# Attention tail on eight cores: two products per query block for the denominators, their parts summed on VectorE onto an eps kept in PSUM, and a changed order of the third query block

**Profiler page.** How to read it: one execution, slowest core, us unless ns; L and a number is a source line. 1 busy time by engine, 2 the same in 40 slices (tenths; PEclk the granted TensorE clock), 3 DMA queues, 4 the chain that set the end, 5 groups by cost and what they waited for, 6 DMA issues and landing times.

```text
span 189.0 us, 10776 instructions; the slowest of 8 cores (188.4 to 189.0 us)
## 1 busy us (share of the span) xinstructions
PE 176.1 (93%) x4410; PEld 155.2 (82%) x4402; DVE 136.3 (72%) x835; ACT 107.6 (57%) x391; POOL 99.9 (53%) x346
## 2 busy tenths in 40 slices
PE   7989999999999999899999999999999999999910
PEld 2879999999898989799999998999999767965300
DVE  6656667677787877766767678778777679777871
ACT  4335675745777778534344443446454889875640
POOL 7436786948666744244444444444444319677252
PEclk9996999999999999969999999999999999999985
DMA  3333311300000000000000000030303100000007
GB/s 87 110 85 89 83 66 41 100 12 3 5 3 3 5 7 3 3 3 5 3 3 3 5 3 3 5 87 20 77 20 85 32 0 3 0 2 3 0 0 222
DMA packets 4641, 6.13 MB, mean 32 GB/s; under 512 B 944, under 2 KB 3376, under 8 KB 4592
## 3 DMA queue, kind: packets, MB, share of 16 engines
q1 hardware_dynamic: 4160, 4.86, 9.6%
q10 hardware_dynamic: 432, 0.59, 1.2%
HBM read 3.02 MB, written 1.05 MB: 22 GB/s over the span
## 4 chain that ended last, share of the span: by engine, by line
PE 88%; DVE 4%; issue 2%; DMA 2%; POOL 1%; ACT 1%; POOLq 0%; DVEq 0%
PE bank L579 22%; PE bank L608 16%; PE bank L618 13%; PE bank L595 13%; PE bank L575 9%; PE bank L756 3%; PE bank L837 2%; PE bank L727 2%; PE bank L745 2%; DMA image<-x 2%; PE bank L822 1%; PE bank L571 1%; PE bank L808 1%; PE bank L636 1%; PE bank L800 1%
## 5 line engine op out<-in xcount | busy, mean ns | idle before, releaser
L440 POOL TENSOR_TENSOR rest_ring<-image,high_ring 128x32 f32<-128x32 f32 x187 | 46.2, 247 | 48.0 <-DVE high_ring L893 45.6
L608 PE MATMUL bank<-down_ring,w_low 128*128 128x32 f16 x1260 | 69.6, 177 | 0.2 <-ACT down_ring L1160 0.2
L1160 ACT ACTIVATE down_ring<-high_ring 128x32 f16<-128x32 f16 x189 | 43.1, 228 | 45.5 <-DVE high_ring L893 40.7
L900 DVE SCALAR_TENSOR_TENSOR low_ring<-bank,rest_ring 128x32 f16<-128x32 f32 x187 | 35.9, 192 | 28.8 <-PE bank L618 22.0
L575 PE MATMUL bank<-warm 128*128 128x128 f16 x257 | 55.4, 219 | 0.0
L608 PEld LDWEIGHTS bank<-down_ring,w_low 128*128 128x128 f16 x1260 | 49.5, 96 | 0.4 <-DVE high_ring L893 0.3
L595 PE MATMUL bank<-high_ring,w_high 128*128 128x30 f16 x756 | 47.6, 177 | 0.0
L618 PE MATMUL bank<-low_ring,w_high 128*128 128x30 f16 x756 | 47.5, 177 | 0.0
L595 PEld LDWEIGHTS bank<-high_ring,w_high 128*128 128x128 f16 x756 | 32.5, 96 | 4.8 <-issue 1.4
L893 DVE SCALAR_TENSOR_TENSOR high_ring<-bank,image 128x32 f16<-128x32 f32 x187 | 34.8, 186 | 1.2 <-PE bank L595 0.9
L579 PE MATMUL bank<-high_ring,w_high 128*128 128x32 f16 x189 | 33.5, 177 | 1.9 <-issue 0.9
(11 more groups left out here) (154 smaller groups left out, 279.7 us busy)
## 6 DMA issues: line engine op xcount, KB each, us to landing
wts<-conv_w SPq DMA_DIRECT2D x3, 320.0 KB, 4.6
image<-x SPq DMA_DIRECT2D x2, 384.0 KB, 3.5
out<-rows SPq DMA_DIRECT2D x2, 256.0 KB, 3.1
out<-rows ACTq DMA_DIRECT2D x2, 256.0 KB, 3.3
low_high<-high_rows SPq DMA_DIRECT2D x6, 64.0 KB, 2.4
low_high<-low_rows SPq DMA_DIRECT2D x6, 64.0 KB, 2.5
high_ones<-high_rows SPq DMA_DIRECT2D x6, 64.0 KB, 2.0
rows_cst<-places SPq DMA_DIRECT2D x1, 256.0 KB, 3.7
```

What stands on the lines that cost most here:

```text
L440: nc.gpsimd.tensor_tensor(rest_ring[:, step_of(k, s) % RING, :], source_row(k, s), high_of(k, s), ALU.subtract)\
L608: nc.tensor.matmul(convolved(k, s)[:, to], w_low[:, k, d, :], down_of(*before_step(k, s))[:, of], start=False, stop=False, skip_group_chec ...
L900: nc.vector.scalar_tensor_tensor(out=low_of(k, s), in0=convolved(k, s), scalar=0.0, in1=rest_ring[:, step_of(k, s) % RING, :], op0=ALU.max ...
L1160: act.activation(down_of(k, s), high_of(k, s), ACT.Copy, scale=1.0 / LOW_SCALE).then_inc(down_ready, 1)
```

**Old kernel.**

| what | before |
|---|---|
| time, median of 3 | 191.25 us |
| profiled execution, its time / its span | 190.85 us / 189.0 us |
| spans of the 8 cores | 188.4 to 189.0 us |
| PE busy | 176.1 us (93%) |
| DVE busy | 136.3 us (72%) |
| ACT busy | 107.6 us (57%) |
| POOL busy | 99.9 us (53%) |
| granted TensorE clock, 164 to 180 us | 1.00 of full speed |
| busy in 164.00 to 168.64 us | PE 4.52, DVE 2.66, ACT 3.63, POOL 4.10 us |
| busy in 168.64 to 172.50 us | PE 3.71, DVE 3.12, ACT 2.60, POOL 2.85 us |

**Reference program.**

```python
# x: (8, 64, 64, 64)
for K in (k_td, k_dt, k_lr, k_rl):            # four scans, 63 steps each
    new = cur + relu(row_conv(prev, K))       # 9 taps, 64 -> 64 channels
# then linear attention, HEADS = 4, DIM_HEAD = 32, 4096 tokens
q, k, v = split(conv1x1(group_norm(x), w_qkv))
q = elu(q) + 1.0
k = elu(k) + 1.0
k_sum = k.sum(axis=2)
kv = einsum('bhnd,bhne->bhde', k, v)
qk_sum = einsum('bhnd,bhd->bhn', q, k_sum)
out = einsum('bhnd,bhde->bhne', q, kv) / (qk_sum[..., None] + 1e-6)
out = group_norm(conv1x1(out, w_out)) + residual
```

**Modification.** The key sums' high and low parts stand side by side in one tile of 8 columns. Per 128 tokens the high part of the queries is multiplied by both at once, and the low part by the high sums, into 8 and 4 columns: 16 products for a block in place of 24. The PSUM columns are filled with eps/2 by VectorE beforehand, and VectorE sums the two halves (`denominator_sums`); ScalarE's `denominators_ready` goes. The scale moves into the identity that turns the reciprocals. ScalarE makes all high parts, and VectorE makes the low part of unit 3, between the third queries and the key sums. The third queries are projected ahead of the gatherings of key blocks 1 and 2; the denominators of the third block come ahead of the first reciprocals' turn, and one 512-column filler product (`keep_busy`) of two is left there, none later.

```diff
-GATHERED_AFTER = {(KEYS, 1): 0, (QUERIES, 1): PAIRED, (KEYS, 2): 1, (QUERIES, 2): 2}
+GATHERED_AFTER = {(KEYS, 1): (0,), (QUERIES, 1): (PAIRED,), (QUERIES, 2): (1, 2)}
-HIGH_BY_POOL = 5
+LOW_BY_DVE = 3
@@ TensorE
             def denominators(i):
                 pe.wait_ge(sums_ready, 3)
-                pe.wait_ge(q_low_ready, 2 * i + 2)
+                pe.wait_ge(eps_written, i + 1)
+                pe.wait_ge(q_low_ready, 2 * i + 2 - (2 * i + 1 >= LOW_BY_DVE))
+                if 2 * i + 1 >= LOW_BY_DVE:
+                    pe.wait_ge(q_low_by_dve, 1)
...
-                    for of, by in ((q_high, sums_high), (q_high, sums_low), (q_low, sums_high)):
-                        last = nc.tensor.matmul(den_ps[i][:, n * SUM_COLUMNS:(n + 1) * SUM_COLUMNS], of[:, u, here], by[:, :],
...
+                    nc.tensor.matmul(den_ps[i][:, to[0]], q_high[:, u, here], sums_parts[:, :], start=False, stop=False,
+                                     skip_group_check=True)
+                    last = nc.tensor.matmul(den_ps[i][:, to[1]], q_low[:, u, here], sums_parts[:, 0:HEADS],
+                                            start=False, stop=True, skip_group_check=True)
...
             denominators(0)
             denominators(1)
+            denominators(2)
             reciprocals_turned(0)
             turn_sums()
-            keep_busy(2, z_ps[1])
+            keep_busy(1, z_ps[1])
             reciprocals_back(0)
+            reciprocals_back(1)
             reciprocals_turned(1)
-            reciprocals_back(1)
             mixed()
-            denominators(2)
             reciprocals_back(2)
             reciprocals_back(3)
+            reciprocals_turned(2)
             output(0)
-            reciprocals_turned(2)
             denominators(3)
-            keep_busy(1, z_ps[1])
             reciprocals_back(4)
             reciprocals_back(5)
+            output(1)
             reciprocals_turned(3)
-            output(1)
             reciprocals_back(6)
             reciprocals_back(7)
@@ VectorE
+            def low_of_queries(u):
+                dve.wait_ge(q_high_ready, u + 1)
+                nc.vector.tensor_tensor(q_low[:, u, :], qp[:, u, :], q_high[:, u, :], ALU.subtract).then_inc(q_low_by_dve, 1)
+
+            def eps_halves(i):
+                if i == 1:
+                    dve.wait_ge(fold_norm_ready, 2)
+                else:
+                    dve.wait_ge(elu_done, {0: projection_of(KEYS, 2, 0), 2: 2 * UNITS - 2, 3: 2 * UNITS - 1}[i] + 1)
+                nc.vector.memset(den_ps[i][:, 0:PAIR * SUM_COLUMNS], EPS_ATTN * QK * QK * SUM / 2).then_inc(eps_written, 1)
+
+            def denominator_sums(i):
+                dve.wait_ge(den_done, i + 1)
+                parts = den_ps[i][:, 0:PAIR * SUM_COLUMNS].rearrange("p (n t h) -> p n h t", n=PAIR, t=2)
+                nc.vector.tensor_reduce(den[:, i], parts, mybir.AxisListType.X, ALU.add).then_inc(den_summed, 1)
...
                     if (what, i, d) == (QUERIES, GROUPS_OF - 1, 0):
+                        eps_halves(2)
+                        denominator_sums(0)
                         reciprocal(0)
+                if (what, i) == (KEYS, 2):
+                    for n in range(2):
+                        eps_halves(n)
...
                 if (what, i) == (QUERIES, 2):
+                    low_of_queries(LOW_BY_DVE)
                     key_sums()
+            eps_halves(3)
+            denominator_sums(1)
             reciprocal_low(0)
             reciprocal(1)
+            denominator_sums(2)
             normalised(0)
+            reciprocal(2)
+            normalised(1)
             reciprocal_low(1)
-            normalised(1)
             normalised(2)
-            reciprocal(2)
+            reciprocal_low(2)
             output_stats(0)
-            reciprocal_low(2)
+            normalised(4)
+            denominator_sums(3)
             reciprocal(3)
-            normalised(4)
+            output_stats(1)
             reciprocal_low(3)
-            output_stats(1)
@@ ScalarE
-            high_of_queries(2, 0)
+            for d in range(2):
+                high_of_queries(2, d)
             act.wait_ge(sums_ready, 2)
             act.activation(gathered[:, :], gather_ps[:, 0:AUG], ACT.Copy).then_inc(gather_ready, 1)
             exponential(QUERIES, 3, 0)
-            denominators_ready(0)
             exponential(QUERIES, 3, 1)
-            denominators_ready(1)
             reciprocal_high(0)
```

More of the change, by code:

```diff
@@ L60 @@
 AUG = C + 1
-SUM_COLUMNS = 32
+SUM_COLUMNS = 2 * HEADS
 EPS_GN, EPS_ATTN = 1e-5, 1e-6
@@ L175, in build @@
         to_rows = sb("to_rows", [2 * PAIR * HEADS, PAIR, P], F16)
-        den_eps = sb("den_eps", [P, 1])
+        ident_recip = sb("ident_recip", [P, P])
         halves_16 = sb("halves_16", [P, C], F16)
@@ L208, in build @@
         sum_heads = sb("sum_heads", [P, HEADS])
-        sums_high = sb("sums_high", [P, SUM_COLUMNS], F16)
-        sums_low = sb("sums_low", [P, SUM_COLUMNS], F16)
+        sums_parts = sb("sums_parts", [P, SUM_COLUMNS], F16)
         den = sb("den", [P, GROUPS_OF, PAIR, HEADS])
@@ L236, in build @@
         bias_ps = bank[4][0:1, 0:P], bank[6][0:1, 0:P]
-        sums_ps = bank[7][:, 0:HEADS]
+        sums_ps = bank[7][:, CHUNK - HEADS:]
         den_ps = bank[6:8] + bank[2:4]
@@ L271, in build @@
         q_high_ready, q_low_ready = sem("q_high_ready"), sem("q_low_ready")
-        q_high_by_pool = sem("q_high_by_pool")
+        q_low_by_dve = sem("q_low_by_dve")
         k_high_ready, k_low_ready = sem("k_high_ready"), sem("k_low_ready")
@@ L278, in build @@
         mix_done, mix_ready, sums_ready = sem("mix_done"), sem("mix_ready"), sem("sums_ready")
-        den_done, den_ready = sem("den_done"), sem("den_ready")
+        den_done, den_summed, eps_written = sem("den_done"), sem("den_summed"), sem("eps_written")
         recip_made, recip_turned = sem("recip_made"), sem("recip_turned")
@@ L462, in prepare_tail @@
                     nc.gpsimd.tensor_copy(ident_16[:, :], ident)
+                if s == 15:
+                    nc.gpsimd.tensor_scalar(ident_recip[:, :], ident, RECIP_LOW / DEN, None, ALU.mult)
                 if s == 10:
@@ L489, in _ @@
             nc.gpsimd.memset(minus_half[:], -0.5)
-            nc.gpsimd.memset(den_eps[:], EPS_ATTN * QK * QK * SUM * DEN / RECIP_LOW)
-            for sums_part in (sums_high, sums_low):
-                nc.gpsimd.memset(sums_part[:], 0.0)
             nc.gpsimd.memset(tok_parts[:, :, :, 2 * C:], 1.0)
@@ L516, in low_of_queries @@
             def low_of_queries(u):
[L518 to L525, removed]
+                pool.wait_ge(q_high_ready, u + 1)
                 nc.gpsimd.tensor_tensor(q_low[:, u, :], qp[:, u, :], q_high[:, u, :], ALU.subtract).then_inc(q_low_ready, 1)
@@ L543, in _ @@
             for u in range(UNITS):
-                low_of_queries(u)
+                if u != LOW_BY_DVE:
+                    low_of_queries(u)
             for n, u in enumerate(BY_POOL):
@@ L798, in denominators @@
                     u, here = 2 * i + n // CH, slice(n % CH * P, (n % CH + 1) * P)
-                    for of, by in ((q_high, sums_high), (q_high, sums_low), (q_low, sums_high)):
-                        last = nc.tensor.matmul(den_ps[i][:, n * SUM_COLUMNS:(n + 1) * SUM_COLUMNS], of[:, u, here], by[:, :],
-                                                start=of is q_high and by is sums_high, stop=of is q_low,
-                                                skip_group_check=True)
+                    to = slice(n * SUM_COLUMNS, (n + 1) * SUM_COLUMNS), slice(n * SUM_COLUMNS, n * SUM_COLUMNS + HEADS)
+                    nc.tensor.matmul(den_ps[i][:, to[0]], q_high[:, u, here], sums_parts[:, :], start=False, stop=False,
+                                     skip_group_check=True)
+                    last = nc.tensor.matmul(den_ps[i][:, to[1]], q_low[:, u, here], sums_parts[:, 0:HEADS],
+                                            start=False, stop=True, skip_group_check=True)
                 last.then_inc(den_done, 1)
@@ L807, in reciprocals_turned @@
                 pe.wait_ge(recip_made, i + 1)
-                nc.tensor.matmul(turned_ps(i), recip[:, i].rearrange("p n h -> p (n h)"), ident, start=True, stop=True,
+                nc.tensor.matmul(turned_ps(i), recip[:, i].rearrange("p n h -> p (n h)"), ident_recip[:, :], start=True, stop=True,
                                  skip_group_check=True).then_inc(recip_turned, 1)
@@ L846, in _ @@
                     queries(i)
[L847 to L851, removed]
+                for group in GATHERED_AFTER.get((what, i), ()):
+                    if group == PAIRED:
+                        gather_parts()
+                    else:
+                        gather(group)
                 if (what, i) == (QUERIES, 0):
@@ L1078, in key_sums @@
                 of = gather_ps[:, C:AUG]
```

(13 more changed lines are left out.)

**Forecast.** TensorE, almost always busy, was taken to run level with a loop through exponential, elu, reciprocal, turn and spread. First output 0.8 to 1.0 us late, about 0.6 us won back: +0.3 us, so 191.5 us, range 190.3 to 192.4 us.

**Outcome.** New time over old: 1.035, so slower.

| what | before | after |
|---|---|---|
| time, median of 4 runs each | 190.99 us | 197.70 us |
| ratio, 95% interval | | 1.035 [1.033, 1.0369] |
| profiled execution, its time / span of its slowest core | 190.85 / 189.0 us | 198.55 / 196.7 us |
| spans of the 8 cores | 188.4 to 189.0 us | 192.4 to 196.7 us |
| mean granted TensorE clock of the 8 cores | 0.966 to 0.987 | 0.901 to 0.953 |

The change made the kernel 6.7 us slower, where 0.3 us had been predicted. The place to look is the granted clock, the share of TensorE's full clock that it was given, by stretches.

The account below looks back on a forecast made before the run.

Parts of the forecast that it names:

- 0.9 us of denominators: On TensorE, four denominator blocks of 16 products, about 0.47 us each instead of 0.70, give back 0.9 us.
- 0.4 us of fillers: On TensorE, two filler products go, at some 0.2 us each.
- Its way to the other side: VectorE's slack absorbs the added pieces, TensorE's list alone sets the end: 190.0 us; faster by over 0.5% had chance 0.24.
- The forecast first reciprocal, 0.5 us late: On VectorE, the first reciprocal, at 168.34 us before, was expected near 168.85 us.
- 0.35 and 0.3 us: Delays ahead of the first reciprocal: key sums some 0.35 us later, then eps fill and sum, 0.1 and 0.2 us.
- The low part of one query unit: Unit 3's low part on VectorE runs to 166.85 us; key sums, startable at 166.50, and the exponential come 0.35 us later.
- The eps fill and the sum: On VectorE, one fill and one sum of halves ahead of the first reciprocal, estimated at 0.1 and 0.2 us.
- ScalarE's first denominator pass: First of four removed ScalarE passes of 0.29 us, said to lie in the way to the first reciprocal.
- The first output was put 0.8 to 1.0 us late: First spread about 0.5 us late; VectorE's queue, reciprocal 2 ahead of the second normalising product, makes the output 0.8 to 1.0 late.
- The term of winning back: After the first output, about 0.6 us is won back: third block's denominators already made, one filler less in the way.

**Why the prediction was wrong.**

**The main cause is TensorE's clock.** The changed kernel took 197.70 us against 190.99. TensorE ran out of work: in the slowest core's trace it waited 0.93 us ahead of the third denominators, and in all eight cores its granted clock fell from 1.00 to 0.50 (2.4 to 1.2 GHz) between about 168 and 173 us. A second wait, or hole, follows ahead of the third spread of the reciprocals, 0.79 us there. Most of the tail then ran at half clock: an output product took 1079 ns for 616. With filler products laid into both holes, the two removed ones put back and nothing else changed, all eight cores kept 1.00 up to 180 us and the time was 192.32 us, so that 5.4 of the 6.7 us were the clock.

**The step that failed: every duration was taken at full clock.** The prediction counted 0.9 us of denominators and 0.4 us of fillers as time given back by TensorE, set the longer waits of the other engines against it, and came to +0.3 us. It took the list of TensorE as the thing to shorten, and never asked what the clock would do once that list ran dry. The trace of the kernel before had the hint: 1.00 up to 180 us, with TensorE almost always busy, and 0.50 in every core by 185 us, once its products were done. Its way to the other side was a gain, 190.0 us; the slower one by clock wasn't in it, and its upper bound of 192.4 us had no room for it. The Trainium skill has the rule (page "TensorE: Matmul & The Clock Gate", section "What's actually happening"): the clock gate passes half or all of the pulses by how busy TensorE has lately been. The trace agrees: 0.50 and 1.00 are the levels seen, and in all eight cores of the changed kernel the fall came after the first hole.

**Which parts of the change empty TensorE.** Two groups of edits do, and each was enough without the hole of the other.
- Fewer products ahead of a later reciprocal. Two blocks of 16 products end about 0.4 us sooner than two of 24, while the eps fill and the sum on VectorE stand between the elu and the first reciprocal, which come 1.00 us apart instead of 0.63. With the tail's order of before on both engines the hole there was 1.02 us, the clock fell in all cores and the kernel took 195.08 us. With that order, a third product per 128 tokens (24 for a block) and the old fillers the hole was 0.61 us, the clock held in all cores of the profiled execution and the kernel took 191.75 us. The products and the fillers came back together there, so what each gave isn't known; in the changed kernel itself a third product alone left a hole of 0.54 us, and the clock fell all the same, in four cores before the second hole (197.33 us).
- The changed order of the third block. The third denominators no longer lie ahead of the third spread, and VectorE makes the low part that this spread waits for only behind the third reciprocal and the second normalising product. With the first hole filled alone TensorE still waited 1.32 us ahead of the third spread, three of eight cores lost the clock there for the rest of the outputs, and the kernel took 195.36 us. With the old order on both engines this hole was gone; which of the two moves opened it wasn't tried. The moved denominators also lengthen the first hole: they waited for GpSimd's low part of the queries, which ended 0.23 us after VectorE's eps fill, and the first turned reciprocals began 3.20 us after the start of the fourth queries for 2.83 with the old order.

The fillers taken away are not the cause by themselves: without them the kernel before took 190.73 us (0.9997 [0.9985, 1.0009]), and with them alone put back the changed kernel took 197.50 us, though four of eight cores then held the clock in the profiled execution. Nor are the query parts moved to VectorE and ScalarE: with them back on GpSimd and the old order it took 194.85 us, with a hole of 0.96 us.

**The sum of the queues was also too small: +0.3 us predicted, about +1.5 us at full clock.** The forecast first reciprocal, 0.5 us late, was right in size (0.43 us from the start of the fourth queries: 2.41 against 1.98), and partly by luck, for it was wrong in its parts, and its own terms, 0.35 and 0.3 us, add up to 0.65 and not 0.5. The low part of one query unit, moved to VectorE, was to delay the key sums by 0.35 us; they came only 0.11 us later (0.31 us after the fourth queries' first product for 0.20), and the elu behind them 0.06 us later. The eps fill and the sum took the rest, 0.37 us for the 0.3 estimated. ScalarE's first denominator pass, which the prediction saw in the way to the first reciprocal, wasn't: it ended at 168.25 us, while VectorE was at the elu until the reciprocal began at 168.28 us, so taking it away gave nothing there. The first output was put 0.8 to 1.0 us late; with both holes filled, at full clock, it came 1.39 us late. Of this 0.94 us, for the 0.6 forecast, was won back up to the second output, 0.45 us late. Then it was lost again: VectorE makes the fourth sum and reciprocal behind a normalising product, the turn could begin only at 177.74 us (11.03 us after the start of the fourth queries for 9.09 before), TensorE waited 0.76 us for their low part, and the last two outputs began 1.75 us late. The term of winning back has the wrong sign at the end, since VectorE's order for the fourth reciprocal was left out of it.

**What stayed right:** the saving in products is nearly of the size read; two blocks of 24 products take 0.4 us more than two of 16. What wasn't tried alone is the third queries ahead of the two gatherings. Up to the fourth queries they cost nothing that shows: these began at 165.45 to 166.49 us in the eight cores before, and at 165.23 to 166.71 us with both holes filled. Behind that their share stays open, as does that of the smaller query-part moves at full clock.

**What to carry to other kernels.**

When a change takes work from a TensorE that is nearly always busy, first find where the freed time shows up. If it comes off the end it is gain; if it opens a hole in front of a wait for another engine, it can cost the clock, and then everything behind it. Fill or avoid the hole before counting the saving, and look at the granted clock of every core, since the slowest one is the time: an execution in which four cores of eight held the clock still took 196.66 us. And when a wait is put down to one engine, look at what else the program waits for there.

**What the runs showed of the hardware.**

- Short holes are enough. With the old order and 16 products TensorE waited 1.01 to 1.02 us in every core and the clock fell in every core; with 24 products and the old fillers besides, the wait was 0.61 us, and the clock held in every core of the profiled execution. The length of the longest wait alone doesn't decide: with a third product in the changed kernel, two cores lost the clock after a single wait of 0.53 to 0.54 us. The same wait need not do it either: with the old fillers put back in the changed kernel, four cores kept the clock through both holes. I had not expected a wait of 1 us to matter. No threshold is read from this.
- The same work can go either way. With the first hole filled, in one execution, two cores with the same program and nearly the same busy time of TensorE (2.95 and 1.68 us of two stretches of 3 us, 2.94 and 1.68) parted: one stayed at 1.00, the other fell and took 193.3 us for 189.0. The same page of the Trainium skill, "TensorE: Matmul & The Clock Gate", in the section "What's actually happening", says that the window over which activity is watched is free-running and doesn't reset at a kernel's start. Such a spread could follow from that; no run here shows the window itself.
- Once lost, the clock came back late, and not in every core. In the changed kernel one core of eight was at 1.00 again from 178 us, and it was the fastest, 192.4 us for up to 196.7; four more had it back between about 184 and 187 us, and three not before 188 us. With the old order four of eight had it back by about 181 us.
